# Loads a phase ahead, u by ScalarE's silu, and fewer small VectorE instructions in a perceiver layer

**Trace summary.** The page is one execution under the profiler, slowest core; times in us unless marked ns, Lnnn a source line. Parts: engine busy times, 40 slices in busy tenths (PEclk is TensorE's granted clock), DMA queues, the critical chain, the costliest instruction groups (busy, mean ns, idle before and its releaser), DMA issues.

```text
span 1153.1 us, 12823 instructions
## 1 busy us (share of the span) xinstructions
PE 967.5 (84%) x4042; PEld 499.1 (43%) x4042; DVE 926.1 (80%) x1284; ACT 722.4 (63%) x1291; POOL 859.1 (75%) x617
## 2 busy tenths in 40 slices
PE   6866498899988998989898998889898998776845
PEld 4342244344534453444544453545444454432333
DVE  2312497989998899879997899789997999899935
ACT  2214464687667775867676767777676767765524
POOL 0610799898888897888887888788878888899700
PEclk9567598999999999989998999989998999989977
DMA  8501450344017310453017400632036401400010
GB/s 333 183 19 70 205 184 19 129 194 154 3 54 274 123 61 19 176 201 119 19 51 260 170 15 20 245 140 110 19 111 237 147 18 38 147 1 0 3 35 19
DMA packets 22060, 124.71 MB, mean 108 GB/s; under 512 B 3496, under 2 KB 4136, under 8 KB 9449
## 3 DMA queue, kind: packets, MB, share of 16 engines
q1 hardware_dynamic: 16376, 89.09, 20.8%
q10 hardware_dynamic: 5616, 34.81, 8.1%
HBM read 115.23 MB, written 8.65 MB: 107 GB/s over the span
## 4 chain that ended last, share of the span: by engine, by line
PE 35%; DVE 27%; ACT 13%; issue 11%; POOL 6%; DMA 6%; SPq 1%; ACTq 0%; DVEq 0%; POOLq 0%
PE bank L985 21%; DVE state L860 12%; PE acc L985 9%; DMA x_in<-in_x 3%; POOL state L578 3%; ACT decay L643 3%; ACT soft L629 3%; DVE raw L843 2%; DVE sg L904 2%; DVE u L970 1%; DVE hm L917 1%; ACT hid L660 1%; POOL rstd L541 1%; DVE u L977 1%; PE bank L1103 1%
## 5 line engine op out<-in xcount | busy, mean ns | idle before, releaser
L578 POOL TENSOR_TENSOR state<-w,brep 128x512 f32<-128x512 f32 (+1 forms) x352 | 613.2, 1770 | 41.3 <-PE acc L985 34.8
L860 DVE TENSOR_TENSOR_SCAN state<-decay,state 128x512 f32<-128x512 f32 (+1 forms) x352 | 587.1, 1693 | 45.6 <-POOL state L578 25.7
L985 PE MATMUL acc<-state,ident 128*128 128x512 f32 x832 | 409.9, 608 | 25.7 <-DVE state L860 23.9
L643 ACT ACTIVATE decay<-delta,neg_a 128x496 f32<-128x496 f32 x512 | 328.9, 669 | 99.7 <-DVE state L860 99.0
L985 PEld LDWEIGHTS acc<-state,ident 128*128 128x128 f32 x832 | 148.0, 192 | 183.3 <-issue 113.2
L586 POOL TENSOR_TENSOR state<-state 128x512 f32<-128x512 f32 x96 | 122.6, 1277 | 39.4 <-DVE state L860 39.3
L629 ACT ACTIVATE soft<-x_in,nmr,rstd 128x256 f32<-128x256 f32 x64 | 33.2, 589 | 87.0 <-POOL nmr L544 87.0
L985 PE MATMUL bank<-xn_t,in_w 128*128 128x512 f32 x128 | 68.5, 663 | 22.9 <-DVE u L977 14.8
L609 POOL TENSOR_TENSOR w<-delta,u 128x512 f32<-128x512 f32 x32 | 40.0, 1275 | 46.2 <-ACT delta L768 46.2
L538 POOL TENSOR_TENSOR ve<-mv,eps 128x4 f32<-128x4 f32 x24 | 4.9, 203 | 81.6 <-DVE mv L847 81.6
L985 PE MATMUL bank<-out_w,u 128*128 128x256 f32 x256 | 57.4, 382 | 6.7 <-DVE u L851 6.7
(11 more groups left out here) (138 smaller groups left out, 1354.7 us busy)
## 6 DMA issues: line engine op xcount, KB each, us to landing
keys<-in_keys_t SPq DMA_DIRECT2D x32, 1028.0 KB, 6.5
keys<-in_keys_n SPq DMA_DIRECT2D x32, 1024.0 KB
brep<-b_scratch ACTq DMA_DIRECT2D x32, 1024.0 KB, 6.7
x_scratch<-x_in SPq DMA_DIRECT2D x8, 512.0 KB, 2.6
res<-x_scratch SPq DMA_DIRECT2D x8, 512.0 KB, 5.3
out<-res SPq DMA_DIRECT2D x8, 512.0 KB, 3.1
x_in<-in_x SPq DMA_DIRECT2D x7, 512.0 KB, 7.8
brep<-in_w_gateT SPq DMA_DIRECT2D x1, 1024.0 KB, 12.5
```

The lines of the kernel that those rows point to most:

```text
L578: nc.gpsimd.tensor_tensor(state[state_buffer(odd, g)][:, 0:count, :], w[:, m, :].unsqueeze(1).to_broadcast((P, count, TOK)), brep[:, n:n + ...
L643: last = nc.scalar.activation(decay[:, to + i, :, 1:LEN], d, ACT.Exp, scale=neg_a[:, m, n + i:n + i + 1])
L860: nc.vector.tensor_tensor_scan(flat, decay[:, of:of + count, :, :].rearrange("p c q l -> p (c q l)"), flat, 0.0, ALU.mult, ALU.add).then_i ...
L985: return nc.tensor.matmul(o, l, r, start=first, stop=last)
```

**Old kernel.**

| | before |
|---|---|
| median of 3 runs | 1156.97 us |
| the profiled execution, its time | 1154.96 us |
| its span | 1153.1 us |
| TensorE busy | 967.5 us (84%) |
| VectorE busy | 926.1 us (80%) |
| GpSimd busy | 859.1 us (75%) |
| ScalarE busy | 722.4 us (63%) |
| chain of waits, largest shares | PE 35%, DVE 27%, ACT 13% |
| a load of x_in, median from issue to landing | 7.8 us |

**Task.**

```python
def xattn(x, keys_in):                       # attention, one head of 256
    q, k, v = x @ Wq.T + bq, keys_in @ Wk.T + bk, keys_in @ Wv.T + bv
    attended = softmax(q @ k.T / 16) @ v
    return (x + attended) @ Wo.T + bo

def mixer(x):                                # 512 inner channels, 16 states
    h = x @ in_w.T + in_b
    u = silu(conv3(h) + conv_b)              # depthwise, along the 32 tokens
    dlr, B = split(u @ x_proj_w.T + x_proj_b)
    delta = softplus(dlr @ dt_w.T + dt_b)
    s[t] = exp(delta[t] * A) * s[t-1] + delta[t] * u[t] * B[t]
    return (s.sum(states) + u * D_param) @ out_w.T + out_b

def ffn(x):                                  # 1024 hidden, ternary weights
    gate, up = silu(bitlinear(x, w_gate)), bitlinear(x, w_up)
    return bitlinear(gate * up, w_down)

def act_quant(x):                            # in front of every bitlinear
    scale = 127.0 / clip(max(abs(x), axis=-1), 1e-5)
    return clip(round(x * scale), -128, 127) / scale

x = x + xattn(norm(x), ctx); x = x + mixer(norm(x)); x = x + ffn(norm(x))
```

**Patch.** Five edits, and new numbers in the four tables of steps.

1. SyncE issues the load of a block's tokens and of its first three key tiles at the end of the key loads of the phase before, instead of at the start of its own phase behind the last output store.
2. u: ScalarE applies Silu in place; before, ScalarE made a Tanh into PSUM and VectorE a product (the taps and biases were halved for that, which is dropped).
3. Key bias: the eight small matrix multiplications of a block are all made ahead of the first score, and VectorE adds the constant to all four columns in one instruction instead of four.
4. Row scales of the feed-forward: the floor is divided by hs once for a block (two new small instructions on 4 columns), and each row group then takes three small instructions behind its maximum instead of four; two of them give sh, where it were three.
5. The projection of the next tile of the mixer waits for the convolution, not for u.

```diff
-    ("silu", [61, 63, 66, 66]),
-    ("tanh_u", [60, 61, 68, 68]),
-    ("stats1", [4]),
-    ("rstd1", [0]),
-    ("xn1", [5]),
-    ("turn1", [3]),
-    ("u_evac", [58, 60, 64, 65]),
+    ("silu", [62, 67, 67, 68]),
+    ("stats1", [1]),
+    ("rstd1", [0]),
+    ("xn1", [4]),
+    ("turn1", [2]),
+    ("u_evac", [58, 61, 63, 63]),
...
-                if pre and scan:
-                    reach(sp, x1_stored, j - 2, 16)
-                    sp.dma_start(x_in[par][:, :, :], t["x"][j]).then_inc(x_loaded, 16)
...
                 if pre:
-                    for k in range(3):
-                        load_keys(k)
                     if not scan:
+                        for k in range(3):
+                            load_keys(j, k)
                         load_mixer_weights()
                         load_ffn_weights()
                     for k in range(3, len(KEY_LOADS)):
-                        load_keys(k)
+                        load_keys(j, k)
+                    if j + 1 < BLOCKS:
+                        reach(sp, x1_stored, j - 1, 16)
+                        sp.dma_start(x_in[1 - par][:, :, :], t["x"][j + 1]).then_inc(x_loaded, 16)
+                        for k in range(3):
+                            load_keys(j + 1, k)
                     reach(sp, res_biased[1], j, 1)
                     sp.dma_start(t["x1_scratch"][j], x_in[par][:, :, :]).then_inc(x1_stored, 16)
...
-                    elif part == "tanh_u":
+                    elif part == "silu":
                         reach(act, conv_done, b, 2 * g + 2)
-                        nc.scalar.activation(bank[:, (D, E)[g % 2], :], u[par][:, g, :], ACT.Tanh)\
-                            .then_inc(tanh_done, 1)
+                        nc.scalar.activation(u[par][:, g, :], u[par][:, g, :], ACT.Silu).then_inc(u_ready, 1)
...
-                    elif part == "silu":
-                        reach(dve, tanh_done, b, g + 1)
-                        nc.vector.scalar_tensor_tensor(u[par][:, g, :], bank[:, (D, E)[g % 2], :], 1.0, u[par][:, g, :],
-                                                       ALU.add, ALU.mult).then_inc(u_ready, 1)
...
                         nc.vector.tensor_tensor(hs[:, :], low, ag[:, :], ALU.mult).then_inc(alphas_ready, 1)
+                        reach(dve, alphas_ready, b, 4)
+                        nc.vector.reciprocal(low, hs[:, :]).then_inc(alphas_ready, 1)
+                        reach(dve, alphas_ready, b, 5)
+                        nc.vector.tensor_scalar(hfloor[:, :], low, 1e-5, None, ALU.mult).then_inc(alphas_ready, 1)
...
-                        nc.vector.tensor_scalar(ht[:, g:g + 1], hm[:, g:g + 1], hs[:, g:g + 1], 1e-5,
-                                                ALU.mult, ALU.max).then_inc(hclip_done, 1)
+                        nc.vector.tensor_scalar(ht[:, g:g + 1], hm[:, g:g + 1], hfloor[:, g:g + 1], 1.0 / 127.0,
+                                                ALU.max, ALU.mult).then_inc(hclip_done, 1)
                         reach(dve, hclip_done, b, g + 1)
-                        nc.vector.reciprocal(hr[:, g:g + 1], ht[:, g:g + 1]).then_inc(hinv_done, 1)
-                        nc.vector.tensor_scalar(beta[:, g:g + 1], ht[:, g:g + 1], ffn_s[:, 2:3], None, ALU.mult)\
-                            .then_inc(beta_ready, 1)
-                        reach(dve, hinv_done, b, g + 1)
-                        nc.vector.tensor_scalar(sh[:, g:g + 1], hr[:, g:g + 1], hs[:, g:g + 1], 127.0,
-                                                ALU.mult, ALU.mult).then_inc(hscale_ready, 1)
+                        nc.vector.reciprocal(sh[:, g:g + 1], ht[:, g:g + 1]).then_inc(hscale_ready, 1)
+                        nc.vector.tensor_scalar(beta[:, g:g + 1], ht[:, g:g + 1], hs[:, g:g + 1], ffn_s[:, 2:3],
+                                                ALU.mult, ALU.mult).then_inc(beta_ready, 1)
...
-                        nc.vector.tensor_scalar(kb[:, one], bank[:, D, KB_AT:KB_AT + 1], kb_const[:, 0:1], None, ALU.add)\
-                            .then_inc(kb_ready, 1)
+                        if g == 0:
+                            nc.vector.tensor_scalar(kb[:, :], bank[:, D, KB_AT:KB_AT + GROUPS], kb_const[:, 0:1], None,
+                                                    ALU.add).then_inc(kb_ready, 1)
...
-                        after(pe, u_ready, b, g - 1)
+                        after(pe, conv_done, b, 2 * (g - 1))
```

More of the change, by code:

```diff
@@ L38 @@
     ("x_max", [10]),
-    ("out_proj", [2, 2]),
[L40 to L57, removed]
+    ("x_evac", [13]),
+    ("h_turn", [29, 35, 68, 78]),
+    ("h_evac", [32, 36, 71, 77]),
+    ("h_max", [22, 32, 55, 73]),
+    ("xn3", [7]),
+    ("x2", [5, 5]),
+    ("scale_h", [29, 34, 69, 75]),
+    ("gate", [16, 18, 23, 27, 42, 48, 57, 68]),
+    ("stats3", [5]),
+    ("scale_x", [11]),
+    ("x_turn", [10]),
+    ("finish", [33, 64, 76, 84]),
+    ("down", [30, 59, 73, 81]),
@@ L58 @@
+    ("y_last", [0]),
+    ("tanh", [14, 17, 21, 26, 37, 45, 52, 68]),
+    ("up", [12, 13, 21, 25, 36, 46, 51, 65]),
+    ("hidden", [16, 19, 25, 29, 44, 49, 66, 69]),
+    ("out_proj", [2, 2]),
+    ("rstd3", [6]),
 ]
 PRE = [
-    ("dt", [74, 80, 87, 87]),
-    ("attend", [23, 25, 37, 44]),
-    ("silu", [61, 63, 66, 66]),
[L63 to L66, removed]
-    ("query", [4]),
-    ("x1", [51, 51]),
-    ("stats2", [52]),
@@ L70 @@
-    ("mix_in", [56, 58, 59, 61]),
-    ("q_evac", [10]),
-    ("attn_out", [46, 46]),
-    ("tanh_u", [60, 61, 68, 68]),
-    ("xn1", [5]),
-    ("x_proj", [68]),
-    ("x_dbl", [70]),
-    ("score", [8, 12, 23, 32]),
-    ("stats1", [4]),
-    ("p_evac", [19, 26, 34, 43]),
-    ("u_evac", [58, 60, 64, 65]),
[L81 to L84, removed]
-    ("rstd1", [0]),
-    ("evac2", [55]),
-    ("times_u", [82, 82, 87, 87]),
@@ L88 @@
[L88 to L92, removed]
-    ("turn1", [3]),
[L94 to L97, removed]
+    ("p_evac", [19, 28, 34, 41]),
+    ("conv", [59, 61, 66, 66]),
+    ("mix_in", [58, 58, 60, 61]),
+    ("turn1", [2]),
+    ("zt_evac", [26, 33, 40, 44]),
+    ("x_proj", [67]),
+    ("x_dbl", [72]),
+    ("p_sum", [19, 30, 37, 43]),
@@ new lines @@
+    ("exp", [13, 19, 29, 35]),
+    ("stats1", [1]),
+    ("p_turn", [16, 25, 33, 41]),
+    ("turn2", [55]),
+    ("add1", [47]),
+    ("times_u", [82, 82, 87, 87]),
+    ("silu", [62, 67, 67, 68]),
+    ("evac1", [5]),
+    ("z_turn", [24, 32, 40, 45]),
+    ("u_evac", [58, 61, 63, 63]),
+    ("dt", [73, 82, 85, 86]),
+    ("x1", [49, 51]),
+    ("stats2", [52]),
+    ("softplus", [81, 87]),
+    ("attn_out", [46, 46]),
+    ("query", [4]),
+    ("s_max", [14, 16, 28, 33]),
+    ("b_load", [78, 78, 81, 84]),
@@ L98 @@
+    ("rstd1", [0]),
+    ("attend", [22, 28, 35, 44]),
+    ("xn2", [53]),
+    ("score", [9, 12, 23, 29]),
+    ("q_evac", [8]),
+    ("xn1", [4]),
+    ("z_evac", [22, 32, 37, 43]),
+    ("p_last", [18, 25, 32, 39]),
+    ("rstd2", [53]),
+    ("add2", [58]),
+    ("evac2", [55]),
 ]
 LAST = [
[L103 to L121, removed]
+    ("stats3", [15]),
+    ("x_evac", [9]),
+    ("xn3", [8]),
+    ("tanh", [17, 25, 25, 25, 44, 59, 71, 79]),
@@ L122 @@
+    ("x_max", [16]),
+    ("h_turn", [38, 42, 86, 87]),
+    ("rstd3", [32]),
+    ("out_proj", [8, 11]),
+    ("gate", [16, 27, 32, 38, 70, 72, 78, 79]),
+    ("up", [21, 21, 27, 28, 41, 51, 78, 81]),
+    ("x_turn", [20]),
+    ("h_evac", [28, 58, 79, 87]),
+    ("scale_h", [26, 29, 77, 81]),
+    ("finish", [68, 73, 87, 87]),
+    ("hidden", [16, 27, 37, 40, 71, 72, 78, 80]),
+    ("h_max", [33, 52, 76, 86]),
+    ("down", [40, 73, 86, 87]),
     ("y_last", [2]),
+    ("scale_x", [8]),
+    ("x2", [4, 14]),
@@ L123 @@
 ]
 PREPARE = [
-    ("mixer_weights", [10]),
-    ("qk", [5]),
[L128 to L134, removed]
+    ("scales", [23]),
+    ("vo_evac", [14]),
+    ("abs_sum", [6, 11, 14, 14]),
+    ("vo", [9]),
+    ("vo_rep", [10]),
+    ("qk", [5]),
+    ("mixer_weights", [6]),
+    ("total", [12]),
+    ("quantise", [44, 50, 52, 59]),
 ]
@@ L297, in perceiver_layer @@
         hm = sb("hm", [P, GROUPS])
+        hfloor = sb("hfloor", [P, GROUPS])
         ht = sb("ht", [P, GROUPS])
-        hr = sb("hr", [P, GROUPS])
         sh = sb("sh", [P, GROUPS])
@@ L358, in perceiver_layer @@
         res_biased = [sem(f"res_biased{k}", 1) for k in range(2)]
-        kb_ready = sem("kb_ready", GROUPS)
+        kb_ready = sem("kb_ready", 1)
         q_done = sem("q_done", HALVES)
@@ L379, in perceiver_layer @@
         conv_done = sem("conv_done", 2 * TILES)
-        tanh_done = sem("tanh_done", TILES)
         u_ready = sem("u_ready", TILES)
@@ L398, in perceiver_layer @@
         xclip_done = sem("xclip_done", 1)
-        alphas_ready = sem("alphas_ready", 4)
+        alphas_ready = sem("alphas_ready", 6)
         beta_ready = sem("beta_ready", GROUPS)
@@ L410, in perceiver_layer @@
         hclip_done = sem("hclip_done", GROUPS)
-        hinv_done = sem("hinv_done", GROUPS)
         hscale_ready = sem("hscale_ready", GROUPS)
```

(36 more changed lines are left out.)

**After the run.** The kernel now needs 4.4% less time.

The changed kernel took 1103.29 us (median of 4 runs, 1100.49 to 1107.78), the kernel before 1154.88 us beside it: a ratio of 0.956, 95% interval 0.951 to 0.9615. That is 4.4% or 51.6 us faster. In the profiled executions the span fell from 1153.1 to 1106.0 us. One execution among the experiments, a slow one over 1.5% above the fastest of its kernel, is left out of their comparisons.

A forecast was written before the change was run, and what follows sets the result against it. The prediction held a middle block bound by three engines taking turns, not by one. It gave 1157 - 25 (loads) - 20 (VectorE) + 16 (table loads) as 1136, then 1131 us with the reordered tables, range 1106 to 1158 us.

The forecast's parts named there:

- Loads a phase ahead bring 3.5 us a phase over seven phases, 25 us: Start of a phase: without the token load's wait behind the output store, 3.5 us a phase over seven phases, 25 us less.
- 41 us of table loads let 2 us a block through, 16 us: ScalarE where u is made: if silu and Exp share no table, 41 us of loads, 2 us a block felt, 16 us more.
- Two thirds of VectorE's 30 us come back, 20 us: VectorE's queue: silu products, sh products and key-bias additions shrink by 30 us of 926; two thirds count, 20 us less.
- the reordered tables hide a little more, 5 us: Norm chains: the reordered tables of steps should hide a little more of them, taking the forecast from 1136 to 1131 us.
- a VectorE busy for 28.1 of 29 us where u is made: Making of u: VectorE's queue is full there, 28.1 of 29 us busy, the ground for counting two thirds of 30 us.

**Why the prediction missed.**

The forecast was 1131 us with a range of 1106 to 1158 us, the result 1103.3 us: the right direction, and a gain of 26 us forecast where 51.6 us were measured.

**Main cause of the outcome: the early issue of the loads.** With the load of the tokens and of the first key tiles issued a phase ahead and nothing else changed, the kernel took 1122.5 us against 1155.9 us; with everything changed but these loads late, 1134.8 against 1103.3 us. That is 33.4 and 31.5 us of the 51.6 (31 us by the ratios, with 22 to 40 us in the interval of the first).

**The sum was added up wrong by 8 us.** 1157 - 25 - 20 + 16 is 1128 and not 1136, and with 5 us less for the tables 1123, not 1131. That leaves 20 us to explain. By medians they are 8.4 us that the early loads brought over the 25 forecast, 8.2 us that the table loads cost less than the 16 forecast, 2.0 us more from VectorE's shorter queue and the new order together (27.0 for 20 + 5), and 1.1 us of a start value of 1155.9 instead of 1157.

**"Loads a phase ahead bring 3.5 us a phase over seven phases, 25 us": this step failed, as it left out the first phase.** The step was read from two waits at the start of a middle phase, 3.7 us of VectorE for the tokens and 3.8 us of TensorE further down the chain. With the early loads alone, the time from the first scan to the last block's first scan fell by 25.9 us. That this meets the 25 us is in part luck: only the last five loads stood behind an output store, these five phases gave 4.1 to 5.6 us each, and the two before them 1.4 and 0.0 us. The first scan also began 11.9 us earlier, for which the forecast had nothing. Of that, 5.2 us are shown: the B rows (the projection of u that the scans need, repeated over the partitions) of block 0 were loaded at the same time as 3.5 MB of keys and tokens for block 1, and landed after 14.3 us (median) instead of 7.8 us. The prediction asked only who waited for the moved load and not which other load it shared the DMA engines with. The other 6.7 us lie in a stretch where TensorE's granted clock was 0.50 in one profiled execution and 0.99 in the other; the clock rose before the moved load was issued, and the cause is left open. The times alone could not show the miss, as 25 us lie inside the interval of 22 to 40 us; the trace of the first phase does.

**"41 us of table loads let 2 us a block through, 16 us": this term was twice too large.** Silu shares no table with Exp: 29 more loads, 37.2 us on ScalarE, where 41 were counted. With Tanh in place of Silu in the same instruction, and no other edit, the kernel took 1095.5 us, so the loads cost 7.8 us (9.5 by the ratios, whose intervals touch). Where u is made, the 2 us a block did come through: 15.8 us with the loads and 13.7 without. ScalarE was busy for 15.74 of 15.90 us there with them, and VectorE for 13.41 of 13.90 us without them, so no more was to be had. Elsewhere in the phase part of it was lost again (0.8 us in scans 4 to 8), so that a middle phase is 1.1 us shorter without the loads. The Trainium skill, ScalarE: Activation LUTs, "What ACT_TABLE_LOAD costs", puts a load at about 1283 ns and adds a drain of about 1380 ns to every switch. The trace has the 1283 ns, but a silu started 0.01 us after its load and the load 0.02 us after the decay before it: the measurement decides, and a switch costs 1.3 us here.

**"Two thirds of VectorE's 30 us come back, 20 us", and "the reordered tables hide a little more, 5 us": close in their sum, not shown apart.** VectorE's work fell by 22.6 us, less than 30 (one of the products that stayed went from 195 to 255 ns, and the scans took 2.6 us more in this execution). The early loads alone took 1122.5 us, and the kernel with all edits but without the table loads of silu 1095.5 us: 27.0 us for the two terms' 25. How they divide is open. The reason given for the first, a VectorE busy for 28.1 of 29 us where u is made, held for the silu products; three of a block's four sh products and all its key-bias additions lie outside that stretch. On the old order of steps, with the loads early in both, 22.4 us less on VectorE with silu's table loads beside it left a middle phase at 121.6 us against 121.4, and the making of u took 16.1 us against 15.3. Most likely the loads on ScalarE took back there what VectorE gave, but no run removes them on the old order. What was left in the profiled executions was 5.0 us in the first phase, where no scans compete, and 7.1 us behind the last block's first scan. The changed code on the old tables took 1114.6 us (ratio 0.958 to 0.974), with the new ones 1103.3 (0.951 to 0.9615); the spans of their profiled executions are equal, 1106.0 us, at granted clocks of 0.959 and 0.942. A middle phase is 1.3 us shorter with the new tables.

**What silu in place is worth alone stays open.** Two tries to put tanh and product back into the changed kernel took 1164.6 and 1179.3 us. In the first, TensorE waited 61.2 us for the product of u, 38.5 of them because the projection of a later tile stood ahead of ready work; in the second, only this chain went back to its old steps, and scans 30 to 36 took 29.8 us instead of 18.0. The order of steps and the form of u belong together, and neither run prices the form alone. What they do show is that the in-place silu frees a bank early: with it the projection waits 5.6 us in all, for the convolution.

**What to carry to other kernels.**

For a load that is moved, read both ends: which engines wait for it, in how many of the phases, and which other transfers it stood beside, above all at the start, where nothing covers them. Work taken from an engine that is 97% busy in a stretch brought nothing to a middle phase here as long as the change loaded its neighbour in the same stretch; look at all engines of that stretch after the change, and count only down to the next one. When engines run in a fixed order, an edit and its order are one thing: putting the old form into the new order measures the misfit.

**What was not expected of the hardware.**

Four loads of 1 MB took a median of 7.8 us to land when alone and 14.3 to 15.8 us beside 3.5 MB issued from another engine. TensorE's granted clock in the first 60 us was 0.76 and 0.79 in the profiled executions of the two kernels with late loads, and 0.86 to 0.89 in the six with early ones, with nearly the same work. Yet in each of the six it rose 1 to 6 us before the first moved load was issued (in the changed kernel at 43.2 us, the load at 48.8), so the link is not explained. The whole-run mean went with the time: executions of the kernel before took 1145.6 us at 0.939 and 1160.7 us at 0.923.
